# Two attention layers, a sine FFN and a soft mixture of experts on 8 cores: stacks of eight heads by TensorE, fp32 value tiles, maxima negated by GpSimd

## The chip, the cores and the metric

The kernel runs on the 8 cores of one Trainium2 chip. Two cores share one of four batch elements: each computes the whole of both attention layers and the FFN for its 512 tokens and 256 features, and half of the output columns at the end. The cores don't talk to each other. The time is that of the slowest core, in microseconds (us).

## The reference, cut to what matters

```python
# x, ctx: [4, 512, 256]; 16 heads of 16; layernorm without weights
def attention0(x, ctx):            # with a relative bias
    q, k, v = norm(x) @ Wq + bq, ctx @ Wk + bk, ctx @ Wv + bv
    s = q @ k.T / 4 + rel_emb[:, i - j + 124]
    return softmax(s) @ v
x = x + tanh(g_xattn[0]) * attention0(x, ctx)
h = norm(x) @ W1 + b1              # 1024 features
x = x + tanh(g_ffn[0]) * (relu(h + c * sin(theta + 0.1 * h)) @ W2 + b2)
x = x + tanh(g_xattn[1]) * (attention1(norm(x), ctx) @ Wo.T + bo)   # no bias term on the scores
x = x + tanh(g_ffn[1]) * soft_experts(layernorm(x))                 # 16 experts, 16 slots each
```

## The kernel before, in words

The program is four blocks, `attention_layer(0)`, `ffn_layer`, `attention_layer(1)` and `expert_layer`. In each block every engine has its own list of instructions, written out by hand, and runs it in order; semaphores join them, and all engines meet at the end of a block. In what follows SP is the queue that issues the DMAs, PE is TensorE, DVE is VectorE, ACT is ScalarE and POOL is GpSimd.

**Stacks.** Products of queries and keys are wanted with more precision than bf16 gives. A projected unit (128 features, that is 8 heads; key units 0 and 1, query units 2 and 3, in `Projection.UNITS`) is evicted twice by ScalarE (`act_unit`, L158 and L159) and cut into three bf16 parts (`cut_unit`, L165 to L169). `sp_part` (L182) stores the parts in DRAM, each as often as it is needed, and `sp_stacks` (L191) loads them back, so that each head has a stack of 96 rows (6 terms of 16 features). A score tile is then one bf16 product of 96 rows; two further rows take in the negated maximum of each query, so the exponential needs no bias.

**Opening.** DVE and ACT normalize x, PE turns it (L530), the units are projected (L149), the values are projected (L210, with a product of one row for their bias, L211) and cut into bf16 parts in `v`. PE and DVE then take the first seven steps of maxima (`FIRST_STEPS`, L558): a step is two products of 512 keys (L465) and their maximum over the keys (L677 in layer 0, where the bias is added on the way; L682 in layer 1). The maxima of a pair of heads are negated and cut by DVE (`negate`, L688 to L695), turned by PE (L514), copied by ACT (L604) and put into the query stacks by a DMA (`store_neg`, L384). In layer 0 the opening has the reciprocal root of the squares of mu as well (L541, L632), which the experts need, and the phases of the sine.

**Slabs.** The relative bias of a head lies in SBUF as a slab in two parts (L378), of which six fit (`NSLAB`). PE adds it to the scores by two products (L485, L487), DVE to the maxima. In the opening SP issues slabs 0 and 1 early, 2 and 3 behind the first stacks, 4 and 5 last; then the slab of head c + 5 when the scores of head c - 1 are done.

**Loop.** For each head c and key tile kt, PE makes the scores (L480), one or two steps of maxima for head c + 4 and the value products of the tile six tiles back (`LAG`). ACT takes the exponential into `prob` (L592). The exponential is used as its upper 16 bits (a bf16 in place) and a remainder in fp16, which DVE (L702, 28 to 32 tiles of the 64) or POOL (L847) makes; `on_dve` says which. The value product of a tile is four products of the upper part by 49 columns (L506) and four of the remainder by 33 (L508). Four heads at a time are combined: two additions (L258, L262, by POOL), then by DVE the reciprocal (L268), in layer 0 its product with the gate (L271), the multiplication (L276) and in layer 0 the addition to x (L710). In layer 0 the loop also loads and cuts the FFN's weights (L445, L610, L817).

**FFN.** Eight tiles of 128 features go through ACT and DVE (L945 to L1006) and POOL (L1035); PE makes the first products (L910) and, six tiles behind, the y products (L923, 12 for a tile). The key unit 0 of layer 1 is projected here.

Of the kernel before, what the change touches and what calls it, by code (L numbers as in the profile page):

```python
# [22 lines left out]
P = 128  # L23
# [3 lines left out]
H = 16  # L27
# [32 lines left out]
FIRST_STEPS = 2 * AHEAD - 1  # L60
LAG = 6
RING = 2 * NT
SHIFT = 8.0
PAIRS = H // 2
# [9 lines left out]
W_AT = (1, 2, 3, 4, 6, 7, 8, 9)  # L74
W1_AT = 10
CUT_AT = (3, 4, 5, 6, 8, 9, 10, 11)
VECTORS = 4


C_IDENT, C_ANTI, C_EXT = 0, P, 2 * P  # L80
C_LAST = 3 * P
# [5 lines left out]
C_PAIR = C_SCALE + 1  # L87
C_ALL = C_PAIR + P

# [9 lines left out]
def heads(ap):  # L99
    return ap.rearrange("p (h d) -> p h d", h=H)  # L100

# [14 lines left out]
class Projection:  # L116
# [6 lines left out]
    def __init__(self, k):  # L123
# [5 lines left out]
        self.stack_in = [many("pair" + str(n)) for n in range(2)]  # L129
        self.stack_in = list(zip(*self.stack_in))  # L130
# [39 lines left out]

    def sp_part(self, sp, layer, u, n):

        w, c = self.UNITS[u]
        if n == 0:
            self.wait_high(sp, layer, u)
        else:
            sp.wait_ge(self.cut[u], 3 * layer + 1 + n)
        terms = [term for term in range(TERMS) if ORDER[w][term] == n]
        step = terms[1] - terms[0] if len(terms) > 1 else 1
        dst = self.k.spread[w].ap()[c * HC:(c + 1) * HC, :, terms[0]:terms[-1] + 1:step].rearrange("h d n t -> (h d) n t")  # L180
        src = self.k.part[:, u, n, :].unsqueeze(1).to_broadcast([P, len(terms), S])
        sp.dma_start(dst, src).then_inc(self.stored[u], 16)  # L182

    def sp_stacks(self, sp, layer, u, others):

        w, c = self.UNITS[u]
        if not others:
            sp.wait_ge(self.stored[u], (layer + 1) * 3 * 16)
        at = slice(c * HC + 2, (c + 1) * HC) if others else slice(c * HC, c * HC + 2)
# [3 lines left out]
    def pe_wait_stacks(self, pe, layer, d):  # L193

        c, n = divmod(d, HC)
        if n in (0, 2):
            for u in (c, KC + c):
                pe.wait_ge(self.stack_in[u][min(n, 1)], (layer + 1) * 16)

    def vfull(self, t):  # L200
        return self.k.remn[:, 0].bitcast(F32).rearrange("p a (b d) -> p (a b) d", d=D)[:, t, :]

    def vrest(self, t):
        return self.k.remn[:, 1].bitcast(F32).rearrange("p a (b d) -> p (a b) d", d=D)[:, t, :]

    def pe_values(self, pe, layer, t, bank):

        k = self.k
        for kc in range(KC):
            pe.matmul(bank, k.ctxT[:, kc, t * P:t * P + P], k.wt[layer][:, 2, kc, :], start=kc == 0, stop=False)  # L210
        pe.matmul(bank, k.ones[0:1, :], k.bv[0:1, layer, :], start=False, stop=True).then_inc(self.v_made, 1)  # L211

    def act_values(self, act, layer, t, bank):
        act.wait_ge(self.v_made, layer * NT + t // 2 * 2 + 2)
        act.activation(self.vfull(t), bank, ACT.Copy)
# [1254 lines left out]
```

## Time and profile before

| | us |
|---|---|
| runs shown (2) | 341.77, 342.81 |
| median | 342.29 |
| the profiled execution | 342.81 |
| its span (core 1, the slowest of 8) | 340.9 |
| opening 0, to the first exponential | 45.3 |
| loop 0, to the FFN | 104.6 |
| FFN | 41.5 |
| opening 1 | 32.9 |
| loop 1 | 71.7 |
| experts, to the end of the span | 44.9 |

The profile shows every instruction of an engine with its start, its length and what ended the idle time before it. A stage is bounded by the engine that has no idle time in it, or by the chain of waits that runs through several. "Granted clock" is the share of full clock that TensorE was given: 1 is 2.4 GHz, 0.5 is 1.2 GHz, and a value between them is the mean of a stretch that has both. DMAs are issued by the SP queue one after the other and land some us later.

### The profile page before, as it was taken

The page shows a single profiled execution, that of the slowest core. Times are in us where ns is not written, and L with a number is a line of the kernel's source. Part 1 is how long each engine was busy: PE and PEld are TensorE (multiplying, and loading weights), DVE is VectorE, ACT ScalarE, POOL GpSimd, SP SyncE. Part 2 cuts the span into 40 slices and gives each one's busy share as a digit, 9 for nine tenths or more (in the row PEclk, how much of TensorE's full clock was granted, in tenths as well). Part 3 has the DMA queues.
Part 4 walks back from the last instruction along what each step waited for, and adds up shares of the span by engine and source line. Part 5 has one row for each costly group of instructions (what it writes and reads, how often), then busy time and mean ns, then how long its engine had stood idle before and what let it go on. Part 6 is the DMA issues. An engine that isn't in the chain of part 4 may idle for free. (4 is left out here: it accounts for less than half of the span.)

```text
span 340.9 us, 5380 instructions; the slowest of 8 cores (332.9 to 340.9 us)
## 1 busy us (share of the span) xinstructions
PE 261.2 (77%) x1974; PEld 151.5 (44%) x1974; DVE 238.7 (70%) x502; ACT 152.9 (45%) x311; POOL 143.5 (42%) x141
## 2 busy tenths in 40 slices
PE   3699570697968966979867698778756878699895
PEld 1344130253534543636656344224433545456685
DVE  2563940857999698775999720979999999684212
ACT  3364130165552753746864224135654658315410
POOL 5243320255692885505535413226684696100000
PEclk9799785599795998999999969878997877999978
DMA  7767989468596660002300244420000000050000
GB/s 184 157 205 203 274 208 155 144 94 165 92 110 137 79 163 32 4 3 92 92 2 0 92 145 123 128 67 2 1 3 0 2 2 0 2 201 2 0 0 33
DMA packets 21892, 28.99 MB, mean 85 GB/s; under 512 B 2021, under 2 KB 16873, under 8 KB 21738
## 3 DMA queue, kind: packets, MB, share of 16 engines
q1 hardware_dynamic: 21866, 28.64, 35.9%
q8 instruction: 16, 0.26, 0.3%
q14 instruction: 10, 0.08, 0.1%
HBM read 21.92 MB, written 6.65 MB: 84 GB/s over the span
## 5 line engine op out<-in xcount | busy, mean ns | idle before, releaser
L592 ACT ACTIVATE prob<-a_sb 128x512 f32<-128x512 f32 x128 | 74.4, 596 | 85.8 <-PE a_sb L487 57.7
L847 POOL TENSOR_TENSOR remn<-prob 128x512 f16<-128x512 f32 x68 | 77.8, 1158 | 72.6 <-ACT prob L592 72.5
L465 PE MATMUL a_mb<-ks,qs 96*128 96x512 bf16 x128 | 46.2, 448 | 36.6 <-DVE a_mx L677 24.1
L702 DVE TENSOR_TENSOR remn<-prob 128x512 f16<-128x512 f32 x60 | 56.0, 952 | 3.4 <-ACT prob L592 3.2
L480 PE MATMUL a_sb<-qs,ks 98*128 98x512 bf16 x128 | 54.5, 427 | 0.8 <-DMA qs<-a_negT 0.3
L677 DVE CUSTOM_DVE_ANT_0 a_mb<-a_mb,a_slabh 128x512 f32<-128x512 f32 x64 | 42.7, 714 | 11.1 <-issue 10.9
L506 PE MATMUL a_ob<-v,prob 128*128 128x49 bf16 x512 | 45.6, 191 | 4.9 <-DVE remn L702 4.9
L682 DVE TENSOR_REDUCE a_mx<-a_mb 128x2 f32<-128x1024 f32 x32 | 38.4, 1214 | 11.0 <-PE a_mb L465 11.0
L506 PEld LDWEIGHTS a_ob<-v,prob 128*128 128x128 bf16 x512 | 38.7, 102 | 12.8 <-DVE remn L702 6.2
L508 PE MATMUL a_ob<-v,remn 128*128 128x33 bf16 x512 | 43.4, 182 | 0.0
L508 PEld LDWEIGHTS a_ob<-v,remn 128*128 128x128 f16 x512 | 34.4, 100 | 15.8 <-issue 6.3
L485 PE MATMUL a_sb<-a_slabh,anti 128*128 128x256 f32 (+1 forms) x64 | 38.9, 608 | 0.0
L465 PEld LDWEIGHTS a_mb<-ks,qs 96*128 96x128 bf16 x128 | 10.9, 106 | 53.0 <-DVE a_mx L677 26.7
L487 PE MATMUL a_sb<-a_slabl,antih 128*128 128x256 f16 (+1 forms) x64 | 24.9, 389 | 0.0
L165 POOL TENSOR_TENSOR prob<-prob,part 128x512 f32<-128x512 f32 x5 | 6.1, 1212 | 36.2 <-ACT part L159 30.8
L923 PE MATMUL ff_yb<-w2p,ff_hidp 128*128 128x256 f32 x96 | 12.9, 285 | 6.5 <-POOL ff_hidp L1035 5.3
L671 DVE MEMSET a_tick<- 128x1 f32 x32 | 1.9, 59 | 21.8 <-DMA a_slabl<-bias_low 15.5
L1348 PE MATMUL a_mb<-identb 128*128 128x512 bf16 x42 | 11.5, 420 | 5.6 <-POOL identb L824 4.7
L480 PEld LDWEIGHTS a_sb<-qs,ks 98*128 98x128 bf16 x128 | 13.1, 102 | 5.8 <-issue 2.8
L1035 POOL TENSOR_TENSOR ff_hidp<-remn,ff_hidp 128x512 fp32r<-128x512 f32 x8 | 10.5, 1321 | 11.5 <-DVE remn L1005 11.5
L923 PEld LDWEIGHTS ff_yb<-w2p,ff_hidp 128*128 128x128 f32 x96 | 11.8, 188 | 8.0 <-POOL ff_hidp L1035 6.3
L229 POOL TENSOR_TENSOR v<-remn,v 128x256 bf16<-128x256 f32 x8 | 5.5, 717 | 21.2 <-ACT v L225 21.2
(206 smaller groups left out, 453.9 us busy)
## 6 DMA issues: line engine op xcount, KB each, us to landing
a_slabh<-bias_high SPq DMA_DIRECT2D x16, 320.0 KB, 6.7
a_slabl<-bias_low SPq DMA_DIRECT2D x16, 160.0 KB, 8.6
ks<-key_stacks SPq DMA_DIRECT2D x4, 576.0 KB, 5.7
qs<-query_stacks SPq DMA_DIRECT2D x4, 576.0 KB, 7.5
a_work<-in_L_ffn_W SPq DMA_DIRECT2D x8, 256.0 KB, 8.7
wt<-in_L_w SPq DMA_DIRECT2D x7, 256.0 KB, 7.9
key_stacks<-part SPq DMA_DIRECT2D x4, 384.0 KB, 4.4
query_stacks<-part SPq DMA_DIRECT2D x4, 384.0 KB, 5.3
```

Of the source, the lines that this page charges most:

```text
L465: mm = pe.matmul(mbank[step % 2][:, m, :], k.qs[0:KROWS, d, t * P:t * P + P], k.ks[0:KROWS, d, :], start=True, stop=True)
L480: mm = pe.matmul(sbank[n % 2][:, :], k.ks[0:KALL, d, kt * P:kt * P + P], k.qs[0:KALL, d, :], start=True, stop=True)
L485: pe.matmul(sbank[n % 2][:, 0:cols], k.anti[:, :], slabh[:, d % NSLAB, x0:x0 + cols].bitcast(F32R), start=False, stop=True, skip_group_che ...
L487: mm = pe.matmul(sbank[n % 2][:, 0:cols], k.antih[:, :], slabl[:, d % NSLAB, x0:x0 + cols], start=False, stop=True, skip_group_check=True)
L506: pe.matmul(obank[buf][:, qt * 64:qt * 64 + VW], hi(buf, kt, qt), k.v[:, kt, d, :], start=kt == 0 and qt == 0, stop=False, skip_group_chec ...
L508: mm = pe.matmul(obank[buf][:, qt * 64:qt * 64 + VLO], remn[:, buf, kt, qt * P:qt * P + P], k.v[:, kt, d, 0:VLO], start=False, stop=kt == ...
L592: act.activation(prob[:, d % 2, kt, :], sbank[n % 2][:, :], ACT.Exp).then_inc(exp_done, 1)
L677: ins = dve.tensor_tensor_reduce(out=mbank[step % 2][:, m, :], in0=mbank[step % 2][:, m, :], in1=back, scale=1.0, scalar=LOWEST, op0=ALU.a ...
L682: dve.tensor_reduce(mx[:, p % 2, d % 2, 2 * g:2 * g + 2], mbank[step % 2][:, :, :], AX.X, ALU.max)\
L702: dve.tensor_tensor(remn[:, d % 2, kt, :], prob[:, d % 2, kt, :], high[:, d % 2, kt, 1::2], ALU.subtract).then_inc(lo_dve, 1)
L847: pool.tensor_tensor(remn[:, c % 2, kt, :], prob[:, c % 2, kt, :], high[:, c % 2, kt, 1::2], ALU.subtract).then_inc(lo_pool, 1)
L923: last = pe.matmul(y_of(j), hidp[:, hp, u % HR, j * P:j * P + P], k.w2p[:, wp, u, :], start=u == 0 and n == 0 and j % 2 == 0, stop=u == FT ...
```

## The change

- *Stacks.* In layer 0 heads 0 to 7 of both operands, in layer 1 the queries of heads 0 to 3, are stacked by PE: selection matrices (`sel`, made by POOL in opening 0) times the three parts, six products of 512 columns for a pair of heads and one operand (`pe_spread`), evicted as bf16 by ACT or DVE (`act_spread`, `dve_spread`). Four of the eight pairs of layer 0 come in head 0 of the loop. The other heads still go by DRAM. The two rows of ones in `ks` come by a DMA, not by a memset.
- *Order of DMAs.* In layer 0 all six slabs are issued ahead of the stacks; the first loads are in another order, and the bias rows are stored from ACT's queue. The weights of the FFN are loaded and cut one head later.
- *fp32 value tiles.* Key tile 3 of heads 0 to 11 in layer 0 and tiles 1 and 3 of heads 2 to 11 in layer 1 have no remainder: the value product is four fp32 products of `prob` by 17 columns of `v32`. `on_dve` leaves DVE one remainder a head there in layer 0, and one in two heads in layer 1.
- *Maxima.* The opening takes six steps; POOL negates the maxima of all pairs but the first, and PE turns them one tile into the next head.
- *Combination.* DVE does it in three pieces between the tiles; the gate comes in with the addition to x.
- *Values.* The bias of layer 0's values is added to x (POOL, in head 5). Layer 1's values are projected in the FFN, behind two of its passes of y products, and evicted there.
- *mu.* Its squares and their sum move to the end of loop 0, its root into the FFN.
- *Idle products.* `fill` has other counts: 2, 2, 2 and 2 in opening 0, and 14, 3, 3, 6 and 2 in opening 1.

```diff
-FIRST_STEPS = 2 * AHEAD - 1
+FIRST_STEPS = 2 * AHEAD - 2
+WHOLE = ((3,), (1, 3))
+WHOLE_FROM = (0, 2)
-W_AT = (1, 2, 3, 4, 6, 7, 8, 9)
+W_AT = (2, 3, 4, 5, 7, 8, 9, 10)
+NEAR = (8, 4)
...
+    def pe_spread(self, pe, layer, w, p, banks):
+        u = self.UNITS.index((w, 0))
+        pe.wait_ge(self.sel_done, 1 + TERMS * (2 if w == KEY else 1))
+        self.wait_high(pe, layer, u)
+        for n in range(3):
+            if n:
+                pe.wait_ge(self.cut[u], 3 * layer + 1 + n)
+            for m in range(2):
+                last = pe.matmul(banks[m][0:KROWS, :],
+                                 self.k.sel[w][:, p, n, m, :, :].rearrange("p d n -> p (d n)"),
+                                 self.k.part[:, u, n, :], start=n == 0, stop=n == 2)
+        last.then_inc(self.spread_made, 1)
...
+    def act_spread(self, act, layer, w, p, banks, heads_taken):
+        self.wait_spread(act, layer, w, p)
+        for m in heads_taken:
+            act.activation(self.k.stacks[w][0:KROWS, 2 * p + m, :], banks[m][0:KROWS, :], ACT.Copy)\
+                .then_inc(self.spread_act, 1)
...
+    def is_whole(d, kt):
+        return kt in WHOLE[layer] and WHOLE_FROM[layer] <= d < H - AHEAD
...
                     sp.wait_ge(ext_stored, 32)
-                    for d in range(2):
+                    for d in range(NSLAB):
                         load_slab(d)
-                    store_parts(0)
-                    load_stacks(0, 0)
...
+                    for qt in range(NT if whole else 0):
+                        mm = pe.matmul(obank[buf][:, qt * 64:qt * 64 + 1 + DH], prob[:, buf, kt, qt * P:qt * P + P],
+                                       k.v32[:, WHOLE[layer].index(kt), d, :], start=False, stop=kt == NT - 1,
+                                       skip_group_check=True)
...
+                    spread(QUERY, 0)
+                    pr.pe_unit(pe, layer, 1, unit_bank[1][:, :], k.ctxT)
+                    spread(KEY, 0)
+                    k.fill(pe, sbank[1][:, :], 2)
+                    first_maxima(0)
...
+                pe.wait_ge(pr.v_high, (layer + 1) * NT)
                 for c in range(H + 2):
...
+                        if biased and c == 0:
+                            pr.wait_spread_out(pe, layer, *NEXT_SPREADS[j])
+                            spread(*NEXT_SPREADS[j + 1])
+                        if j == 0 and negates(c - 1):
...
+                            turn_neg((c - 1) // 2 + 1)
...
+                        if combines(c, 3) not in (None, GROUPS - 1) and kt >= 1:
+                            combine(combines(c, 3), kt - 1)
...
                 for c in range(H):
+                    if negates(c) and c > 0:
+                        negate(c // 2 + 1)
                     for kt in range(NT):
+                        if c == 0 and kt == 2:
+                            negate(1)
-                        if not on_dve(c, kt):
+                        if on_pool(c, kt):
...
+                    if f in (FT, FT + 1):
+                        pe.wait_ge(mixed, f - HB + 1)
+                        pe.wait_ge(k.bv_in, 16)
+                        for t in range(2 * (f - FT), 2 * (f - FT) + 2):
+                            pr.pe_values(pe, 1, t, hb[f % HB][:, t % 2 * D:t % 2 * D + D])
```

## Rows read from the trace of the kernel before

**Rows 1.** The slowest core: span and mean granted clock.

```profile
core 1: 340.9 us, clock 0.885
```

**Rows 2.** Busy time by stretch: us, PE, PEld, DVE, ACT, POOL; clock, DMA share, GB/s.

```profile
45.30:69.60 24.30, 10.89 (x53) 5.02 (x52) 10.95 (x34) 4.91 (x10) 4.58 (x5) 0.65 0.76 159
69.60:126.80 57.20, 47.79 (x495) 27.12 (x493) 47.94 (x126) 30.21 (x63) 38.27 (x36) 0.91 0.72 124
126.80:149.50 22.70, 17.80 (x222) 10.48 (x220) 18.20 (x41) 13.53 (x28) 10.18 (x9) 0.92 0.05 15
191.40:224.30 32.90, 26.78 (x84) 11.72 (x85) 15.46 (x27) 9.89 (x24) 11.49 (x14) 0.82 0.49 144
224.30:278.30 54.00, 40.73 (x448) 21.07 (x446) 52.48 (x63) 30.75 (x65) 35.99 (x33) 0.86 0.01 2
```

**Rows 3.** Timeline of heads 0 to 2 of loop 0 (start, length, engine, line).

```profile
51.38 3.28 SPq L378 DMA_DIRECT2D a_slabl<-bias_low  x1
...
61.23 0.06 DVE L671 MEMSET a_tick<- 128x1 f32 x1 [12.15 <-DMA a_slabl<-bias_low]
...
69.59 0.60 ACT L592 ACTIVATE prob<-a_sb 128x512 f32<-128x512 f32 x1 [0.35 <-PE a_sb L487]
```

**Rows 4.** Timeline of opening 0.

```profile
15.92 1.98 PE L149 MATMUL a_sb<-a_work,wt 128*128 128x512 f32 x4 [0.78 <-DVE a_work L752]
...
31.51 0.69 DVE L677 CUSTOM_DVE_ANT_0 a_mb<-a_mb,a_slabh 128x512 f32<-128x512 f32 x1 [8.81 <-issue]
```

**Rows 5.** Timeline of TensorE in a head of loop 0 at full clock.

```profile
111.53 0.38 PE L480 MATMUL a_sb<-qs,ks 98*128 98x512 bf16 x1
...
115.60 0.38 PE L480 MATMUL a_sb<-qs,ks 98*128 98x512 bf16 x1
```

**Rows 6.** Timeline of loop 0 at a negation and a combination.

```profile
92.16 1.07 DVE L688 TENSOR_SCALAR a_negf<-a_mx 128x8 f32<-128x8 f32 x1
...
99.90 1.22 DVE L276 TENSOR_TENSOR co_out<-co_whole,co_rec 128x256 f32<-128x256 f32 x1
...
103.67 1.03 PE L465 MATMUL a_mb<-ks,qs 96*128 96x512 bf16 x2 [3.82 <-DVE a_mx L677]
```

**Rows 7.** Timeline of a bf16 value tile; below it experts' fp32 products in the chain.

```profile
246.25 0.19 PE L506 MATMUL a_ob<-v,prob 128*128 128x49 bf16 x1
...
246.45 0.38 PE L480 MATMUL a_sb<-qs,ks 98*128 98x512 bf16 x1
...
246.67 0.19 PE L506 MATMUL a_ob<-v,prob 128*128 128x49 bf16 x1
...
326.86 0.81 PE m_bank L1182 x8
...
328.30 1.65 PE m_bank L1182 x8
```

**Rows 8.** The page: costliest groups (busy, mean ns | idle before), last a DMA's landing.

```profile
L702 DVE TENSOR_TENSOR remn<-prob 128x512 f16<-128x512 f32 x60 | 56.0, 952 | 3.4 <-ACT prob L592 3.2
...
L677 DVE CUSTOM_DVE_ANT_0 a_mb<-a_mb,a_slabh 128x512 f32<-128x512 f32 x64 | 42.7, 714 | 11.1 <-issue 10.9
...
a_slabl<-bias_low SPq DMA_DIRECT2D x16, 160.0 KB, 8.6
```

**Rows 9.** Timeline of opening 1.

```profile
197.10 6.20 PE L149 MATMUL a_sb<-a_work,wt 128*128 128x512 f32 x8 [0.78 <-DVE a_work L752]
...
212.81 4.62 DVE L682 TENSOR_REDUCE a_mx<-a_mb 128x2 f32<-128x1024 f32 x4 [8.71 <-PE a_mb L465]
```

**Rows 10.** Timeline of TensorE: y products in the FFN, value products in opening 1.

```profile
176.91 1.67 PE L923 MATMUL ff_yb<-w2p,ff_hidp 128*128 128x256 f32 x12 [1.38 <-POOL ff_hidp L1035]
...
184.80 3.06 PE L923 MATMUL ff_yb<-w2p,ff_hidp 128*128 128x256 f32 x24 [0.17 <-POOL ff_hidp L1035]
...
206.41 1.13 PE L210 MATMUL a_ob<-wt,ctxT 128*128 128x256 f32 x4
...
208.10 1.13 PE L210 MATMUL a_ob<-wt,ctxT 128*128 128x256 f32 x4
```

More of the change, by code:

```diff
@@ L169, in cut_unit, with first_stored @@
         eng.tensor_tensor(part[:, u, 2, :], self.rest(u), part[:, u, 1, :], ALU.subtract).then_inc(self.cut[u], 1)
+    def first_stored(self, layer, u):
+        return NEAR[layer] if u == KC or u == 0 and layer == 0 else 0
     def sp_part(self, sp, layer, u, n):
@@ L186, in sp_stacks @@
         w, c = self.UNITS[u]
-        if not others:
-            sp.wait_ge(self.stored[u], (layer + 1) * 3 * 16)
-        at = slice(c * HC + 2, (c + 1) * HC) if others else slice(c * HC, c * HC + 2)
+        if c == 0:
+            first, last = self.first_stored(layer, u), HC
+        else:
+            first, last = (2, HC) if others else (0, 2)
+        sp.wait_ge(self.stored[u], (layer + 1 if c else 1) * 3 * 16)
+        at = slice(c * HC + first, c * HC + last)
         src = self.k.spread[w].ap()[at].rearrange("h d n t -> (d n) h t")
@@ L195, in pe_wait_stacks @@
         c, n = divmod(d, HC)
-        if n in (0, 2):
+        if layer == 0 and d == 0:
+            pe.wait_ge(self.spread_act, 3)
+        elif layer == 0 and d == 1:
+            self.wait_spread_out(pe, layer, KEY, 0)
+        elif d < NEAR[layer]:
+            if d == 0:
+                pe.wait_ge(self.stack_in[0][1], 16)
+            if d % 2 == 0:
+                self.wait_spread_out(pe, layer, QUERY, d // 2)
+        elif d == NEAR[layer] and not c:
+            pe.wait_ge(self.stack_in[KC][1], 16)
+        elif c and n in (0, 2):
@@ L332, in negates @@
     def negates(c):
-        return c % 2 == 0 and c + 2 < H
+        return c >= 0 and c % 2 == 0 and c + 2 < H
     def combines(c, behind):
@@ L645, in _ @@
                             exp(c, kt)
+                        if biased and c == 0 and kt in (0, 2):
+                            for t in range(kt, kt + 2):
+                                pr.act_mid(act, layer, t)
+                        if biased and c == 0:
+                            take_spread(*NEXT_SPREADS[kt + 1], (0, 1))
+                        if kt == 0 and negates(c - 1):
+                            copy_neg((c - 1) // 2 + 1)
                         if kt == 2 and c >= 2:
@@ L665, in maxima @@
                     dve.wait_ge(max_made, max0 + step + 1)
+                    if p >= 2 and step % 4 == 0:
+                        dve.wait_ge(neg_cut, 3 * (pair0 + p - 2) + 1)
                     if biased:
@@ L780, in _ @@
                     if step == 3:
-                        negate(0)
-                        for t in range(NT):
-                            pr.dve_values(dve, layer, t)
+                        negate_first()
                 def finish_coefficients():
@@ L888, in _ @@
                     pr.sp_part(sp, 1, 0, n)
-                for n in range(2):
-                    pr.sp_stacks(sp, 1, 0, n)
+                pr.sp_stacks(sp, 1, 0, 1)
             @block.tensor
@@ L959, in _ @@
                             .then_inc(relu_done, 1)
+                for n in range(2):
+                    pr.act_values(act, 1, n, hb[(FT + n) % HB][:, :])
                 k.warm(act, ACT.Sqrt)
@@ L1036, in _ @@
                                        ALU.subtract).then_inc(low_done, 1)
+                pool.wait_ge(low_done, FT)
+                for t in range(NT):
+                    pr.rest_values(pool, 1, t)
 def expert_layer(k, a, out):
```

486 lines of the change are left out of this document (311 added, 175 removed).

## The prediction, made before the changed kernel ran

> **What bounds the kernel now.** I read the cores first [rows 1]: the slowest, core 1, spans 340.9 us, and the profiled execution took 342.81, so 1.9 us lie outside the span. I work on core 1 and against 342.81; the two runs shown have their median at 342.29, 0.5 us lower, and I take that off at the end. Then I cut the span where a stage changes (the ScalarE rows of `exp` give the heads) [rows 2]. The first exponential of loop 0 starts at 45.3, that of head 2 at 69.6, of head 12 at 126.8; the loop's last work ends at 149.5. Opening 1 runs from 191.4 to 224.3, its loop to 278.3 for head 12. The reader is to see two things there: between 45.3 and 69.6 no engine is half busy, and in loop 1 (224.3 to 278.3) VectorE is busy 52.48 of 54.0 us while TensorE is at 40.73 and its granted clock only 0.86.
>
> Four places bound the time. (a) Opening 0: the stacks of keys and queries go out to DRAM and back, and VectorE, done with its cuts, has waited 8.81 us when it takes the first maximum at 31.51 [rows 4]. (b) Heads 0 to 2: the slabs of heads 4 and 5 are issued last, the last at 51.38 for 3.28 us, behind stacks of later heads, and VectorE waits 12.15 us for them, to 61.23; since the queues are in order, everything stands, and head 2 starts at 69.59 [rows 3]. (c) Heads 2 to 12 of loop 0: 57.2 us for ten heads, 5.7 each, though the timeline of TensorE has a stretch where TensorE runs without a gap at full clock, 4.07 us from one head's product to the same product of the next (111.53 to 115.60) [rows 5]. The rest is VectorE: a negation of 8 columns that takes 1.07 us, a combination whose multiplication alone takes 1.22, after which TensorE has stood 3.82 us and comes back at half clock (two maxima products in 1.03 us) [rows 6]. (d) Opening 1, where the queries make the same trip, VectorE has waited 8.71 us when it takes the first maximum at 212.81 [rows 9], and the first exponential is at 224.3.
>
> **Opening 0 and heads 0 to 2.** Removed: the trip of the stacks of heads 0 to 7, the squares of mu, the bias products, one of seven steps of maxima. Added: per pair and operand six selection products of 512 columns, at 0.22 us each (a score product of 512 columns from 246.45 to the next product at 246.67 [rows 7]) 1.3 us, and two evictions that I put at the 0.60 us of an exponential [rows 3]; five small steps in POOL's selections lie in front of a need 5 us later. Worked along the chain: the query unit's products, which started at 15.92 behind the key unit's and took 1.98 [rows 4], now come first; I put their end near 18 and the key unit's near 20 (estimates, with the loads in the new order), ScalarE's two evictions and VectorE's three cuts each (about 1.8 us) until about 23, stacks of the first key pair near 27 against 31.5 before. Then TensorE, ScalarE and VectorE take turns: step 3 ends near 34.3, the negated maxima are stored near 36, but the four value products (1.13 us each, without the bias product [rows 10]) and the last eviction of values end near 40.7, and loop 0 waits for that eviction. First exponential at 41.5 instead of 45.3: 3.8 us gained. In head 0 stand four more selections, each waiting for the eviction of the one before: 4 x (1.3 + 1.2 + about 0.3) = 11.2 us, so head 1 starts near 53 and head 2, after the store of its maxima, near 57.2, against 24.3 us for these two heads before: 8.6 gained. All six slabs are now issued ahead of the later stacks, so (b) goes. What is late next is the slab of head 6: SP issues it behind `store_neg(1)`, near 55, and a low slab lands 8.6 us after its issue in the median [rows 8]; VectorE may stand there 2 to 6 us. Term: -12.4 us; bounds -4 (each turn of the chain 0.5 us longer) and -16.
>
> **Loop 0, heads 2 to 12.** One tile in four is now multiplied as fp32. A bf16 tile is eight products, 0.21 us in all at full clock (the value products from 246.25 to the score product at 246.45) [rows 7]. No row has four fp32 products of 17 columns; the nearest are those of the experts' first layer, 128x128 weights and 32 columns: four products (eight records) in 0.81 us at full clock and 1.65 at half [rows 7]. The next group of four needs 0.92 with its neighbour; I take 0.92, so +0.71 a tile. Bounds: +0.6 and +1.44. TensorE's head at full clock is then 4.07 + 0.71 = 4.78, and TensorE is the bound. VectorE has four maxima of 0.71, one remainder of 0.95 (the mean of its row) [rows 8] and a quarter of a combination, 4.4 us at most: it fits. GpSimd is busy 3.8 us a head now [rows 2]; it gives up half a remainder and takes half a negation a head, so it stays under the bound, except in head 5, where four additions of a bias are put in (2.8 us, covered by the lag of six tiles in part). Ten heads x 4.78 = 47.8, and I leave 4.0 of the old 16.5 us of stalls in: 51.8 against 57.2, -5.4. If no stall is left, -9.4; if all are, +7.
>
> A rule of the Trainium skill speaks against this part: in TensorE: Matmul & The Clock Gate, section Weight-path perf modes, weights of 128 columns are loaded fast unless they are fp32. By counting products (four for eight) one would make the tile cheaper than 0.21 us and the sum some 25 us better; the rows say 0.81 against 0.21 [rows 7], and by that rule, the trace agrees.
>
> **Heads 12 to the end of loop 0.** No fp32 tile, the gate's multiplication and the negations gone, the combination in pieces: before, the stretch had 22.7 us [rows 2]. TensorE's head without maxima is 4.07 - 0.88 = 3.2 us; I take 3.6 a head, 4.6 for the tail as it was and 0.4 for the maximum of mu, which now stands at the end: 19.4 against 22.7, -3.3; bounds 0 and -5.
>
> **FFN.** TensorE has four value tiles put between its passes of y products: 1.69 us each (from 206.41 to 208.10 with the bias product between) [rows 10], 6.8 in all. A pass takes 1.67 and had 1.38 of idle time ahead of it (the one at 176.91), and the last two end at 187.9 [rows 10]. The values come behind the pass that ends at 175.5 (one pace of 3.06 before that of 176.91): 175.5 + 6.8 + five passes of 1.67 = 190.7, 2.8 us later. Evictions and remainders of values run beside it. Term +2.8; bounds 0 and +6.
>
> **Opening 1.** The values are gone from it, the queries of heads 0 to 3 come by selection: the query units' products start at 197.10 as before, and the two together took 6.20 us, part of it at half clock [rows 9]; if the idle products hold the clock, the first is done at 199 (1.98 at full clock [rows 4]), its evictions at 200.4, the cuts at 202.2, the stack at 203.7, against a first maximum at 212.81 [rows 9]. Four steps of maxima (the row has four in 4.62 us [rows 9]), negation, store and landing take the rest, to about 213 against 224.3: -11; bounds -6 and -14. The 14 idle products ahead take 3.0 us at full clock and are hidden by the norm, at half clock 6.0 and then 2.6 us stand out.
>
> **Loop 1.** Two tiles in four as fp32 from head 2 to 11: TensorE's head is 4 x 0.22 + 2 x 0.44 + 2 x 0.21 + 2 x 0.92 = 4.0 us; VectorE's falls to two steps of 1.16, half a remainder and a quarter of a combination, 3.3. The negation leaves VectorE here too. Two heads at 4.2 and ten at 4.05: 48.9 against 54.0 [rows 2], -5.1; bounds +4 and -7. Four last heads and the experts as before, 0.
>
> Sum: -12.4 - 5.4 - 3.3 + 2.8 - 11 - 5.1 = -34.4; 342.8 - 34.4 = 308.4, less 0.5: 308 us.
>
> **The rivals.** (1) The stalls stay and the fp32 products come on top: loop 0 needs 57.2 + 7.1 = 64.3 for ten heads (+12.5 on my sum), loop 1 its 54.0 (+5): 325 us. For it speaks that the average head has 1.65 us more than the packed one, in many pieces; against it, that the two largest, negation and whole combination, are edited. (2) The openings give half: selections and evictions in turn are a chain of some 16 handovers, and TensorE may do it at half clock (its windows of openings have 0.65 and 0.82 [rows 2]): +12, 320 us. (3) Slabs pace loop 0: the low one lands 8.6 us after its issue in the median [rows 8], and it is issued one head (4.8) ahead of its need. VectorE then waits 3.8 us a head; covered up to about one head's slack, because TensorE needs that maximum only a head later. Uncovered it is 9 x 3.8 = 34: 342 us, no change. (4) Slower: TensorE, now the bound, falls to half clock in the loops. There a head costs twice, 4.78 more in loop 0 and 4.0 in loop 1, 88 us over twenty heads. The clock of 0.91 and 0.86 in the windows [rows 2] already stands for 18 and 28% of the time at half. From a further 39% on the 34 us are eaten; at 50% the time is 352. Against it: the half-clock stretches follow stands of TensorE (3.82 us [rows 6]), and a TensorE that is the bound doesn't stand. The page named above has, in its section A second HAM failure mode, that small idles between groups of products can make the clock swing; this is what would do it here.
>
> **Chances.** Forecast 0.58 (with all stalls gone it reaches to 298); rival 1 0.17, rival 2 0.15, rival 3 0.06, rival 4 0.04. The range of the forecast itself is 298 to 318; rivals 1 and 2 widen it to 297 to 325. A measurement of this kernel can tell about 2% from no change, 6.8 us: faster 0.93, same 0.04, slower 0.03.
>
> **What would show it.** Right: first `exp` of head 0 near 41 and of head 2 near 57; no wait of VectorE for a slab over 6 us; the fp32 products of a tile in 0.8 to 1.0 us; TensorE over 90% busy in heads 2 to 12 of both loops with VectorE below it; first `exp` of opening 1 some 22 us after its start; the FFN 3 us longer. Wrong: head lengths over 5.5 us in loop 0, a granted clock under 0.8 in the loops, TensorE waiting for ScalarE's evictions of stacks in opening 0, or a tile of four products over 1.3 us.

## The result, and the profile after

Over all executions the kernel before has its median at 343.36 us (12), the changed one at 318.91 us (13, from 313.01 to 356.36). Some executions are slower because the cores of a die have a lower clock, so ratios are taken over the others alone (a kernel with too few of these has only its median here): 0.9171, 95% interval 0.9104 to 0.9238. 343.36 x 0.9171 = 314.9 us, 28 us less. I had said 308, range 297 to 325.

The profiled execution took 319.72 us. First its cores, as in [rows 1]; columns: core, span, mean granted clock.

```profile
core: us from the first to the last instruction, mean granted TensorE clock
...
core 1: 304.7 us, clock 0.938
...
core 5: 299.8 us, clock 0.954
core 6: 317.9 us, clock 0.864
core 7: 312.8 us, clock 0.865
```

Cores 6 and 7 had a lower clock of 0.81 from 20 to 178 us, with one break, so I compare core 1 with core 1 of before: 340.9 to 304.7, 36.2 us. The windows of core 1 between the first exponentials of the heads, the columns as in [rows 2]:

```profile
39.90:54.80 14.90, 13.92 (x79) 6.88 (x78) 9.87 (x32) 10.07 (x22) 7.87 (x12) 1.00 0.33 91
54.80:110.50 55.70, 53.20 (x495) 34.28 (x493) 38.90 (x115) 31.35 (x65) 37.97 (x49) 0.91 0.66 152
...
171.00:194.50 23.50, 19.33 (x78) 8.00 (x77) 15.51 (x29) 8.96 (x18) 11.24 (x14) 0.98 0.40 113
194.50:243.40 48.90, 47.77 (x451) 32.04 (x450) 38.71 (x38) 32.23 (x65) 28.39 (x43) 0.87 0.10 28
```

The reader is to see that TensorE is now busy in 53.20 of 55.70 us of loop 0 and 47.77 of 48.90 of loop 1, where VectorE was at 52.48 of 54.00 [rows 2]; and that in loop 0 its clock is 0.91 all the same. By stage, on core 1:

| stage | before | forecast | after |
|---|---|---|---|
| start to first exp of head 2 | 69.6 | 57.2 | 54.8 |
| loop 0, heads 2 to 12 | 57.2 | 51.8 | 55.7 |
| head 12 to the start of opening 1 | 64.6 | 64.1 | 62.9 |
| opening 1 | 32.9 | 22 | 21.1 |
| loop 1, heads 0 to 12 | 54.0 | 48.9 | 48.9 |
| last heads and experts | 62.6 | 62.6 | 61.3 |
| sum | 340.9 | 306.6 | 304.7 |

(The third row goes to TensorE's first idle product of opening 1, 191.42 before and 173.37 after, so its forecast is -3.3 and +2.8 together.)

Core 1 is not like the other cores in the second row. Before, its 57.2 us for heads 2 to 12 of loop 0 were the longest of the eight; the other seven took 50.2 to 54.4, and the median of all was 51.5. After, the median is 54.8. In the median core these ten heads have grown by 3 us. What loop 0 gains comes behind them: from head 12 to head 15 it is 11.2 us in the median where it was 17.1. Core 7 of before, heads 2 to 12:

```profile
67.20:117.40 50.20, 45.33 (x495) 26.19 (x493) 48.59 (x125) 30.30 (x63) 37.97 (x34) 0.93 0.55 137
```
Opening 1 and its first exponential, on TensorE and ScalarE:

```profile
173.37 3.18 PE L1569 MATMUL a_mb<-identb 128*128 128x512 bf16 x14 [0.95 <-PEq L1093]
176.77 1.09 PE L659 MATMUL a_mb<-const,a_work 128*128 128x128 f32 x8 [0.22 <-DVE a_work L925]
...
178.65 3.70 PE L161 MATMUL a_sb<-a_work,wt 128*128 128x512 f32 x8
```

```profile
194.55 0.60 ACT L746 ACTIVATE prob<-a_sb 128x512 f32<-128x512 f32 x1 [2.69 <-PE a_sb L594]
```

The 14 idle products take 3.18 us, and 0.22 us after their end the normalised x is there. The two units' products need 3.70 us, not 6.20 [rows 9].

What is left in loop 0 stands in the waits of heads 2 to 12 (total, times, longest), in the timeline of VectorE, and in that of SP:

```profile
DVE a_tick L845 <- DMA a_slabl<-bias_low: 10.7, 4, 5.1
DVE a_mb L851 <- issue: 6.1, 4, 2.7
...
PE a_mb L579 <- DVE a_mx L851: 2.5, 2, 1.8
```

```profile
69.20 0.06 DVE L845 MEMSET a_tick<- 128x1 f32 x1 [5.05 <-DMA a_slabl<-bias_low]
```

```profile
61.61 0.53 SPq L500 DMA_DIRECT2D a_slabl<-bias_low  x1
...
63.98 0.84 SPq L500 DMA_DIRECT2D a_slabl<-bias_low  x1
64.86 0.58 SPq L556 DMA_DIRECT2D a_work<-in_L_ffn_W  x1
72.50 0.62 SPq L506 DMA_DIRECT2D qs<-a_negT  x1
```

VectorE waits four times for a low slab, 10.7 us in all, once for 5.05 us until 69.20; the two low slabs before that were issued at 61.61 and 63.98, behind each of them stands 256 KB of FFN weights, and a low slab lands 6.8 us after its issue in the median (core 3). TensorE stood behind it twice (2.5 us), and its clock was at half from 71 to 81 us: head 6 began 9.3 us after head 5, while most heads without a stand took 4.3 to 4.9 (forecast 4.78).

A late slab isn't the only thing that stops TensorE in loop 0. Core 0 lost as much in head 7 (9.4 us), and there TensorE waited for GpSimd:

```profile
81.09 2.79 POOL L1056 TENSOR_TENSOR x<-x,vectors 128x256 f32<-128x256 f32 x4
...
87.02 0.20 POOL L1032 TENSOR_SCALAR a_negf<-a_mx 128x8 f32<-128x8 f32 x1
...
87.93 0.22 PE L637 MATMUL a_ob<-identb,a_neg 128*16 128x128 bf16 x1 [1.88 <-POOL a_neg L1040]
```

GpSimd makes the four bias additions of head 5, then cuts a weight and adds for the combination, and comes to the negation only at 87.02. TensorE stands 1.88 us, and its clock is at half for 6.8 us from 88.7 on.

### The profile page after: what moved, and what is told of

Read it like the earlier page. It is cut to its first block and busy times, and to the rows that moved or that the text cites. A ratio compares the mean times of both kernels' runs of the same rounds, so it can differ in the third digit from the quotient of the medians.

```text
span 317.9 us, 5467 instructions; the slowest of 8 cores (299.8 to 317.9 us)
## 1 busy us (share of the span) xinstructions
PE 284.5 (89%) x2002; PEld 183.2 (58%) x2002; DVE 207.5 (65%) x435; ACT 164.8 (52%) x325; POOL 143.8 (45%) x191
## 5 line engine op out<-in xcount | busy, mean ns | idle before, releaser
L1051 POOL TENSOR_TENSOR remn<-prob 128x512 f16<-128x512 f32 x52 | 57.3, 1105 | 59.9 <-ACT prob L746 59.8
L594 PE MATMUL a_sb<-qs,ks 98*128 98x512 bf16 x128 | 54.4, 426 | 2.6 <-ACT v L315 1.5
L856 DVE TENSOR_REDUCE a_mx<-a_mb 128x2 f32<-128x1024 f32 x32 | 38.5, 1219 | 11.3 <-PE a_mb L579 11.2
L875 DVE TENSOR_TENSOR remn<-prob 128x512 f16<-128x512 f32 x44 | 39.3, 906 | 8.3 <-ACT prob L746 8.0
L625 PEld LDWEIGHTS a_ob<-v,prob 128*128 128x128 f32 x256 | 37.5, 212 | 0.6
L629 PE MATMUL a_ob<-v,prob 128*128 128x49 bf16 x384 | 34.0, 192 | 1.6 <-DVE remn L875 1.6
L625 PE MATMUL a_ob<-v,prob 128*128 128x17 f32 x256 | 34.3, 268 | 0.0
L629 PEld LDWEIGHTS a_ob<-v,prob 128*128 128x128 bf16 x384 | 29.3, 102 | 8.6 <-issue 3.7
L631 PEld LDWEIGHTS a_ob<-v,remn 128*128 128x128 f16 x384 | 26.0, 101 | 13.1 <-issue 9.8
L631 PE MATMUL a_ob<-v,remn 128*128 128x33 bf16 x384 | 32.1, 182 | 0.0
L594 PEld LDWEIGHTS a_sb<-qs,ks 98*128 98x128 bf16 x128 | 15.9, 125 | 6.0 <-ACT v L315 1.9
L601 PEld LDWEIGHTS a_sb<-a_slabl,antih 128*128 128x128 f16 x64 | 6.9, 107 | 17.1 <-issue 17.1
```

The lines of the kernel that those rows point to most:

```text
L594: mm = pe.matmul(sbank[n % 2][:, :], k.ks[0:KALL, d, kt * P:kt * P + P], k.qs[0:KALL, d, :], start=True, stop=True)
L601: mm = pe.matmul(sbank[n % 2][:, 0:cols], k.antih[:, :], slabl[:, d % NSLAB, x0:x0 + cols], start=False, stop=True, skip_group_check=True)
L625: mm = pe.matmul(obank[buf][:, qt * 64:qt * 64 + 1 + DH], prob[:, buf, kt, qt * P:qt * P + P], k.v32[:, WHOLE[layer].index(kt), d, :], sta ...
L629: pe.matmul(obank[buf][:, qt * 64:qt * 64 + VW], hi(buf, kt, qt), k.v[:, kt, d, :], start=kt == 0 and qt == 0, stop=False, skip_group_chec ...
L631: mm = pe.matmul(obank[buf][:, qt * 64:qt * 64 + VLO], remn[:, buf, kt, qt * P:qt * P + P], k.v[:, kt, d, 0:VLO], start=False, stop=kt == ...
L856: dve.tensor_reduce(mx[:, p % 2, d % 2, 2 * g:2 * g + 2], mbank[step % 2][:, :, :], AX.X, ALU.max)\
```

## The experiments

"Stage" is the time from head to head by the first exponentials, and "median" that of a stage over the 8 cores of the profiled execution. I call the stretch of heads 2 to 12 in loop 0 "stage 0", that of heads 0 to 12 in loop 1 "stage 1". The kernel before has 51.5 and 53.1. In its two profiled executions the changed kernel has 54.8 and 53.5 in stage 0, and 48.3 and 48.7 in stage 1.

**The changed kernel again**, unedited.

> The changed kernel itself, beside its variants on one chip. Expected ratio to before 0.91 to 0.93, first exponential of loop 0 near 40 us on cores whose clock rises early and near 46 on those where it rises late, loop 1 heads at 3.9 us. If the clock of 0.81 on two cores in loop 0 belongs to the kernel and not to one execution, some core shows it again.

319.4 us (315.1 to 322.4, 4 executions) beside 343.6 of before. What was new is the first exponential of the 8 cores: 38.3 to 42.1 on four, 45.2 to 46.6 on four (two of eight were late in the first execution). The opening has two lengths, some 6 us apart, with no core between 42.1 and 45.2, and a late core starts everything behind it late.

The two executions also show what stops stage 0. Of the 14 cores that never had the clock of 0.81, ten fell to half clock there: six at a wait of TensorE for a maximum, for whose slab VectorE had waited 3.5 to 5.9 us, and four at the wait for GpSimd's negation. The stands themselves were 1.5 to 3.3 us, the half clock 3.4 to 10.2. Four cores stood 1.0 to 2.0 us and kept full clock; they took 50.8 to 51.9 us.

**No fp32 tile.**

```diff
-WHOLE = ((3,), (1, 3))
+WHOLE = ((), ())
```

> No fp32 value tiles in either loop; remainders go back to VectorE and GpSimd. Theory (TensorE's fp32 tiles buy VectorE's relief): loop 1 goes back from 4.9 us per 1.25 heads, that is from 3.9 to about 4.4 us a head, +5 us; loop 0 stays within 2 us (TensorE 4.07 a head, VectorE about 4.9); total +3 to +7 against the changed kernel. Rival (the fp32 products make TensorE so busy that its clock is held down and the gain is lost): loop 0 shorter by 7 us, total 3 to 10 us less, no clock of 0.81.

324.71 us, ratio to before 0.9448 (0.9351 to 0.9545): the fp32 tiles are worth 5 us by the medians (319.4 above) and 9.5 by the ratios (0.9448 less 0.9171). Stage 0 57.0, stage 1 49.2. Loop 1, which has 20 of the 30 tiles, hardly asks for them alone.

**fp32 tiles in loop 1 alone** (`WHOLE = ((), (1, 3))`).

> fp32 value tiles in loop 1 only. Theory: loop 1 as in the changed kernel (heads 3.9 us), loop 0 between -3 and +3 us: the 0.7 us a head that TensorE gives up are taken by VectorE's half remainder more. Rival (fp32 tiles of loop 0 cost their 12 x 0.7 us in full, nothing pays them back): -8 us.

321.71 us, ratio 0.9353 (0.9239 to 0.9468); stage 0 55.0, stage 1 48.1. The interval overlaps that of no fp32 tile, so no share of this gain is shown for either loop by the time.

**Two fp32 tiles a head in loop 0.**

```diff
-WHOLE = ((3,), (1, 3))
+WHOLE = ((1, 3), (1, 3))
```

> Two fp32 tiles a head in loop 0 instead of one. Theory (TensorE is the bound of loop 0): +0.7 us in each of 12 heads, +8 us, heads of 5.4 us at full clock. Rival (loop 0 is bound by slabs and other waits, TensorE's products fit into them): 0 to +3 us.

328.2 us in the median of 5 (317 to 342), with no ratio. The profile tells more. Stage 0 is 54.2 to 55.8 on all cores, where the changed kernel has 50.8 to 56.3 on cores 0 to 5. Window of stage 0 on core 4 of this kernel:

```profile
53.80:107.90 54.10, 53.99 (x495) 38.70 (x493) 35.13 (x113) 31.95 (x65) 31.33 (x42) 1.00 0.62 154
```

and on the best core of the changed kernel (core 5), and on core 0 of the kernel with all three edits undone (below), which has no fp32 tile and the same other products:

```profile
53.10:103.90 50.80, 48.87 (x495) 31.98 (x493) 37.08 (x111) 31.19 (x65) 38.81 (x49) 1.00 0.70 165
```

```profile
54.10:105.40 51.30, 43.59 (x495) 25.32 (x493) 47.41 (x124) 31.54 (x65) 40.97 (x38) 1.00 0.67 164
```

All three are at clock 1.00. TensorE is busy 43.59, 48.87 and 53.99 us for none, ten and twenty tiles, so ten tiles cost 5.3 and 5.1 us, some 0.52 each. The heads in which TensorE has no gap say a little more: from head 2 to head 3 it takes 4.07 us with no tile, 4.67 with one and 5.28 with two, on every core at full clock, so 0.60 a tile. (Ten such heads would be 40.7 us, not 43.59; the stage has stands, and its busy time is not a clean price.) The rows of core 5 bear out the 0.60: from the start of an fp32 tile to the next product it is 0.81 us, against 0.21 for a bf16 tile.

```profile
58.96 0.96 PE L625 MATMUL a_ob<-v,prob 128*128 128x17 f32 x8
59.77 0.38 PE L594 MATMUL a_sb<-qs,ks 98*128 98x512 bf16 x1
```

Either is below the 0.71 of my sum. With twenty, TensorE works without a stop and at full clock, and the stage is its busy time; with ten, most cores lose what they gain to stands and half clock.

**Idle products from the start.** TensorE multiplies `ones` before the constants are there.

```diff
+                    pe.wait_ge(ones_done, 1)
+                    for _ in range(6):
+                        pe.matmul(mbank[1][:, 1, :], k.ones[:, :],
+                                  k.ones[:, :].unsqueeze(1).to_broadcast([P, S // P, P]), start=True, stop=True)
```

> Six idle fp32 products of 512 columns on the tile of ones at the start of opening 0, from about 1 us on, ahead of the wait for the identity. In the runs so far the first exponential of loop 0 came at 38 to 40 us on the cores whose granted clock was 1 before about 16 us, and at 45 to 47 on those where it rose at 22 or fell again. Theory (that spread of 7 us is the clock of the opening, and the slowest core is nearly always one of the late ones): all cores at 38 to 41, the time 5 to 7 us less. Rival (the spread comes from loads or the shared memory): no change in the spread.

315.29 us (312.2 to 320.2, 6 executions), ratio 0.9185 (0.9095 to 0.9274): the changed kernel's own ratio within the intervals. Six cores now begin at 37.9 to 41.1, two still at 46.3 and 47.4. So the clock is not what splits the opening. The late core 2 shows what does; its GpSimd and VectorE:

```profile
9.76 2.04 POOL L248 MEMSET sel<- 128x2304 f32 x1
11.88 5.32 POOL L252 TENSOR_SCALAR sel<-const 128x128 bf16<-128x128 f32 x12
16.89 1.58 POOL L1014 MEMSET a_slabh<- 128x1536 f32 x1
```

```profile
9.38 2.57 DVE L929 TENSOR_SCALAR a_work<-x,a_mv,a_rstd 128x256 f32<-128x256 f32 x2
12.01 6.49 DVE L936 TENSOR_SCALAR a_tcount<-const 128x8 f32<-128x8 f32 x1
...
19.35 0.69 DVE L945 COPY a_work<-a_mb 128x512 f32<-128x512 f32 x1
```

and the early core 1:

```profile
10.32 1.92 DVE L936 TENSOR_SCALAR a_tcount<-const 128x8 f32<-128x8 f32 x1
```

An instruction of 8 columns stands 6.49 us, until GpSimd's run of 14 instructions ends at 18.47, and behind it stands the copy of the turned x, for which TensorE waits 6.22 us. What decides is when that instruction starts. On core 2 the clearing of `sel` (9.76 to 11.80) holds up the normalisation of x just before it (2.57 us for two, where core 1 needs 0.73), so it starts at 12.01, behind the first of the 12 writes (11.88), and stands until the run is over. On core 1 it starts at 10.32 in the clearing and ends with it. The ten profiled executions with this opening (80 cores) all read so: on 42 cores it starts behind the first write and takes 5.98 to 6.70 us; on the 38 others it starts in the clearing and takes 1.91 or 1.92, or ahead of it and takes 0.30 or 0.31. All 42 have their first exponential at 44.6 us or later, and of the 38 all but two (in the kernel with seven slabs, below) at 42.1 or earlier. How many of the eight are late is chance, two to seven in an execution.

The Trainium skill (SBUF — State Buffer, section Who interferes with whom) states that GpSimd and VectorE, in VectorE's two-port modes, share a port pair under an exclusive lock, which one of them has for a whole instruction. The trace agrees in that VectorE stands while GpSimd works, and not in the extent: it stands through 12 of GpSimd's instructions and the clearing behind them, and on core 1 four small instructions of VectorE (0.17 to 0.27 us) run beside the same writes.

**Seven slabs.** `NSLAB` 6 to 7.

> Seven slabs instead of six, so the slab of a head is issued one head earlier. Theory (VectorE's waits for slabs, 6 to 11 us in heads 2 to 12, set off the stalls of loop 0 and the fall of the clock behind them): heads 2 to 12 take 49 to 50 us instead of 51 to 56, the wait for slabs is gone, time 3 to 5 us less. Rival (the waits lie in VectorE's slack; the stalls come from TensorE and ScalarE): 0 to 1 us.

318.8 us, ratio 0.9319 (0.9192 to 0.9447), no gain. VectorE's waits for slabs are gone from stage 0; on three cores it is 50.9 to 52.0 us. On core 3 it is 63.4, and there TensorE waits:

```profile
PE a_sb L594 <- DMA qs<-a_negT: 6.1, 1, 6.1
```

for the 4 KB of negated maxima, which stand in SP's queue with the slabs. Core 6 has the same wait (4.8 us) and takes 59.5. The wait for GpSimd's negation, 1.5 us, is on six cores, and cores 0, 1, 3 and 7 fall to half clock behind it. Cores 4 and 5 had the clock of 0.81 through the stage and took 56.5.

**All negations by VectorE**; GpSimd's `negate` becomes `negate_dve` in VectorE's loop.

> Maxima negated by VectorE again, at its old places, in both loops. Theory (the fp32 tiles turned out to be worth little in loop 1, 0.5 us in heads 0 to 12; what shortened it from 53 to 48.7 is the negation's leaving VectorE, six pairs at 1 to 1.5 us): loop 1's heads 0 to 12 take 51 to 53 us and loop 0's heads 2 to 12 go up by 2 to 4; time +5 to +8. Rival (the pieces of the combination did it): under +2.

325.8 us in the median of 5 (320.7 to 357.5), with no ratio; stage 0 54.4, stage 1 48.9. GpSimd can no longer be late with a negation here, and stage 0 is not shorter: on all eight cores TensorE now stands 0.9 to 2.7 us for a maximum of VectorE's.

**The combination in one go.**

```diff
-                        if combines(c, 3) not in (None, GROUPS - 1) and kt >= 1:
-                            combine(combines(c, 3), kt - 1)
+                    if combines(c, 3) not in (None, GROUPS - 1):
+                        for piece in range(3):
+                            combine(combines(c, 3), piece)
```

> The combination of four heads by VectorE at one place behind a head's tiles instead of three pieces between them. Theory as for the kernel with VectorE's negation: 0 to +2 us. Rival (a whole combination holds back a maximum long enough for TensorE to stand and its clock to fall, as in the kernel before): +2 us at each of three places in either loop, +5 to +10.

319.8 us in the median of 4 (313.6 to 332.8), with no ratio; stage 0 55.4, stage 1 48.6. Neither of these two nor the fp32 tiles brings loop 1 back to the 53.1 us of before.

**All three undone together.**

> The changed kernel with no fp32 value tile in either loop, all negations by VectorE and each combination in one go behind its head: three undoings together, each of which left heads 0 to 12 of loop 1 at 48.6 to 49.2 us against 48.3 us in the changed kernel and 53.1 us in the kernel before. Theory (the three reliefs overlap: each alone is covered by the others): heads 0 to 12 of loop 1 at 52 to 54 us, loop 0 heads 2 to 12 at 57 to 60 us, time 330 to 336 us. Rival (loop 1 is faster for what is left: the stack loads, the slabs issued earlier or the order of the combine's additions): loop 1 at 49 to 50 us, time 322 to 327 us.

331.95 us (330.0 to 334.3), ratio 0.9736 (0.9656 to 0.9816). Stage 1 is 53.9: the theory held there. Its window on core 0 has VectorE at the bound again, as before; only the granted clock is lower, 0.72 where [rows 2] has 0.86:

```profile
193.70:247.50 53.80, 46.42 (x450) 22.52 (x448) 52.24 (x63) 30.89 (x64) 36.19 (x33) 0.72 0.08 25
```

Stage 0 came out otherwise than expected: 50.9 to 52.3 us on five cores and 57.5 to 63.7 on three, 52.0 in the median instead of 57 to 60, which is the 51.5 of before. What the three give in loop 0 comes in heads 12 to 15 (14.1 against 11.2 us in the median; 17.1 before).

**Early slabs alone**, in the kernel before.

```diff
-                    for d in range(2):
+                    for d in range(NSLAB):
                         load_slab(d)
```

(the two later pairs of calls go away).

> The kernel before with all six slabs of a layer issued in its opening, ahead of the stores of the parts (there two are issued first, two behind the query stacks, two behind the opening), and nothing else. Theory (the early slabs alone take the stall away in heads 0 to 2): head 0 to head 2 from 21.6 us to 15 to 16 us in the median, the first exp no more than 2 us later, the time 335 to 338 us against 343 us. Rival 1 (the slabs only move the stores back): the first exp 4 to 6 us later and the time 341 to 344 us. Rival 2 (head 2 waits for something else than its slab): the stage stays at 20 to 22 us and the time within 1 us of before.

340.94 us, ratio 0.998 (0.9929 to 1.0032), no change: the time is just below rival 1's. The stage from head 0 to head 2 falls from 21.6 to 9.1 us, further than any theory said, but the first exponential moves from 47.3 to 55.9. On core 1 the first maximum now stands at 40.91, against 31.51 [rows 4]:

```profile
40.91 0.69 DVE L672 CUSTOM_DVE_ANT_0 a_mb<-a_mb,a_slabh 128x512 f32<-128x512 f32 x1 [19.75 <-issue]
```

The stacks of the first heads are behind the slabs in the same queue and land later. In the changed kernel the slabs can be early because TensorE makes the first stacks.

**A quiet opening, and the store on another queue.** Two edits on the kernel with idle products from the start. GpSimd clears the selections while it waits for the constants and writes them once x is normalised, ScalarE copies both halves of the turned x; and ScalarE issues the store of the negated maxima.

```diff
+                    pool.memset(k.sel_flat, 0.0).then_inc(pr.sel_done, 1)
+                    pool.memset(slabh[:, :, SLAB_USED:SLAB], 0.0).then_inc(keys_done, 1)
                     pool.wait_ge(ident_in, 16)
...
+                    act.wait_ge(turned, KC)
+                    act.activation(hT[:, 1, :], mbank[0][:, 1, :], ACT.Copy).then_inc(turn_taken, 1)
...
+                    act.wait_ge(neg_copied, pair0 + p + 1)
+                    act.dma_start(k.qs[KROWS:KALL, 2 * p:2 * p + 2, :], negT[:, p % 2, :]).then_inc(neg_in[p % 2], 16)
```

> The changed kernel with the idle first products from 1 us, plus two edits. First: in the opening GpSimd clears the selections while it waits for the constants, writes their 12 parts only when x is normalised, and ScalarE copies both halves of hT. In the runs so far each core whose first exp came at 45 to 47 us had one VectorE instruction of 128x8 elements that stood 5.98 to 6.50 us beside those 12 writes, and no core with its first exp at 38 to 42 us had it. Theory (the writes lock VectorE out, and the hT copy queues behind it): with the copy on ScalarE all 8 cores have their first exp at 37 to 42 us, even where VectorE still stands for 5 us. Rival (the long instruction only goes along with something else, such as a late constant): the cores stay split into 38 to 41 and 45 to 47 us. Second: the 4 KB store of the negated maxima is issued from ScalarE's own queue, behind no slab. Theory (it is the wait of loop 0 in heads 2 to 12): median of that stage from 54.0 us down to 51 to 52.5 us. Rival (the landing is slow whatever the queue, or the other waits take its place): 53.5 to 55 us. The time by both theories: 308 to 312 us; by both rivals 315 to 318 us.

The first part held: the 8 cores have their first exponential at 36.0 to 37.4 us, where each of the changed kernel's two profiled executions had a core at 46.5 or later. VectorE and GpSimd on core 0:

```profile
9.18 0.29 DVE L933 TENSOR_SCALAR a_tcount<-const 128x8 f32<-128x8 f32 x1
...
9.74 0.31 DVE L935 SCALAR_TENSOR_TENSOR a_rem<-a_twhole,const 128x8 f32<-128x8 f32 x1
```

```profile
9.73 5.34 POOL L252 TENSOR_SCALAR sel<-const 128x128 bf16<-128x128 f32 x12
```

The 12 writes take the same 5.34 us, but now start behind that instruction, and nothing of VectorE stands beside them; in this kernel and the next it takes 0.29 or 0.30 us on all 16 cores. What a copy on ScalarE gives beside that, this run does not tell. The second part fell: stage 0 rose from 54.0 to 59.6 us, and TensorE now waits for these very stores, 7.0 us on core 0, where core 1 of the changed kernel had no such wait:

```profile
PE a_sb L586 <- DMA qs<-a_negT: 7.0, 4, 4.3
```

The time was 319.17 us in the profiled execution and 340.2 in the median of 5. A queue of its own did not let the 4 KB pass by the slabs under way. Each issue also takes 0.62 us of ScalarE's queue.

**The same with seven slabs.**

> As the run before, and a ring of seven slabs instead of six. With seven slabs and the store on SP, VectorE's waits for slabs in loop 0 had gone and TensorE's waits for the store of the negated maxima had come in their place. Theory (these two are the whole surplus of loop 0): heads 2 to 12 at 50 to 51.5 us in the median, another 1 to 2 us below six slabs with the same store. Rival (the transfers of the stretch share the 16 engines, so that relief of one is paid by another): within 0.7 us of six slabs.

350.1 us in the median of 6 (330.6 to 362.9); stage 0 60.6. Two cores did in loop 1 what my rival 4 described. Core 4 (columns as above):

```profile
204.00:211.00 7.00, 6.63 (x87) 4.59 (x85) 5.46 (x6) 5.37 (x12) 4.72 (x10) 0.97 0.01 3
211.00:280.00 69.00, 69.00 (x446) 50.58 (x446) 30.09 (x35) 30.19 (x62) 23.32 (x34) 0.51 0.01 1
280.00:332.00 52.00, 44.28 (x273) 32.10 (x273) 22.22 (x58) 14.91 (x36) 2.22 (x4) 0.89 0.11 39
```

The clock fell at 211.3 and stayed at half for 68.3 us, though TensorE's rows are busy in all of them; stage 1 took 74.4 us instead of 49. Just before it fell TensorE had stood 0.37 us (to 208.4) and begun the first fp32 tile of the loop (208.7); the last ended at 273.8, and the clock rose at 279.5. Core 7 reads the same: first tile 218.3, fall 220.9, last tile 283.4, rise 289.2. The other six cores run the same products at full clock for most of the loop.

## Why the prediction was right or wrong

**Opening 0 and heads 0 to 2: the mechanism right, its spread over the cores missed.** On core 1 the chain came as worked out: first exponential at 39.9 (forecast 41.5), head 1 11.0 us later (11.2 forecast), head 2 at 54.8 (57.2). The 12.15 us for slabs are gone, the longest wait for one is 5.1 (2 to 6 forecast). The experiment with early slabs alone adds why both edits are needed. What failed is the sentence "five small steps in POOL's selections lie in front of a need 5 us later": I looked only at who needs the selections and not at who works beside the writing of them. It costs 6 to 7 us on the cores it hits, and in the execution of 315.14 us a late one (core 2, 313.3) sets the time.

**Loop 0, heads 2 to 12: bound right, the gain not there.** I forecast -5.4; it was -1.5 on core 1 and +3 in the median. TensorE is the bound (53.20 of 55.70), and a head without a gap takes 4.67 us, under my 4.78, because an fp32 tile costs 0.60 more than a bf16 one and not 0.71 (0.81 for the tile, as in [rows 7], where I took 0.92). Two steps failed. The first is the start: I read 57.2 us and 16.5 us of stalls off core 1, the longest of eight; the median had 51.5, so there was less to win. The second is "I leave 4.0 of the old 16.5 us of stalls in". The fastest core has 4.1 (50.8 less ten heads of 4.67), but on most cores a stand is followed by half clock, and the median is 54 to 55. The stands come from two terms. Late slabs are one: rival 3 was half right, since a slab 3.5 us late or more stops TensorE (head 5 takes 7.4 to 10.8 us on the six cores hit, 3.9 to 4.9 on the other eight), once and not nine times; shorter waits cost nothing, as core 5 shows with 10.7 us of them (the longest 2.9) at full clock. The other is GpSimd, where I wrote that its additions in head 5 are "covered by the lag of six tiles in part" and put nothing in the sum: the negation behind them is late, and head 7 takes 6.4 to 7.0 us where the clock holds and 9.3 to 9.7 where it falls. Rival 1, that fp32 products only come on top, fell: without them the time is 5 to 9.5 us longer.

**Heads 12 to the end, and the FFN.** Forecast -0.5 together, measured -1.7: the loop's last work ends 19.6 us behind head 12 (19.4 forecast), and the FFN is 1.4 us longer (2.8 forecast). **Opening 1.** -11 forecast, -11.8 measured; the 14 idle products were hidden at full clock as said, so rival 2 fell there. No run takes the selections or the moved values away alone, so how the 11.8 us divide between them is not shown. **Loop 1.** 48.9 forecast and measured on core 1, but not for one reason: fp32 tiles, negations and combination each change it by under 1 us alone and by 5.6 together. VectorE was at the bound with 52.48 of 54.00 us, and with any two of the three in place the stage stays at 49.2 us or less.

**The sum.** -34.4 forecast, -36.2 on core 1, -28 in the time of the slowest core; the medians of the eight spans are 338.5 and 306.5, 32 apart. That core 1 came so near the forecast is in part luck: opening 0 gave 2.4 us more than forecast, loop 0 3.9 less. Before, core 1 was the slowest and all spans lay within 332.9 to 340.9. After, cores 0 to 5 of the profiled execution have 299.8 to 308.8, and in an execution of 315.14 us they lie from 299.7 to 313.3. Late openings and half-clock stretches fall on some cores, and of eight cores one is nearly always hit. A sum worked out on one core says nothing of that.

**Rival 4.** I gave TensorE at half clock in the loops 0.04 and argued that "a TensorE that is the bound doesn't stand". The window of 69.00 busy us at 0.51 refutes the argument: half clock outlasted work without any stand. The two traced cores have a mean clock of 0.854 and 0.844; single cores of 0.83 to 0.86 are in most executions of the last two kernels, so it seems frequent there. Two of the 13 executions of the changed kernel took 352.7 and 356.4 us, with cores at a mean clock of 0.74 to 0.76; they have no trace. A core with the third clock value below for 150 us had a mean of 0.864, so 0.74 to 0.76 is lower than that or the long half clock alone has made it; it may be both. What starts the long half clock stays open, and so does why the last two kernels fall into it more often: the store by ScalarE, its 0.62 us in ScalarE's order, or the earlier opening can be behind it, and no run parts them.

Open as well: what paces the slabs. Seven slabs, or another queue for the small store, only moved the wait. A kernel that takes bytes out of heads 2 to 8 wasn't tried, nor one with the bias additions elsewhere than in head 5.

## What to carry to other kernels

When several edits relieve one engine, undo them together as well as one at a time: each alone was worth under 1 us in loop 1, the three 5.6. Read the same window on all eight cores, before the forecast and after it; a stage of the slowest core can be the worst of eight, and then its gain is partly not there. The cores at clock 1.00 give the price of the work, and the spread between cores is what the slowest pays. Before filler work is put in a gap of GpSimd, look at what VectorE has to do in that gap.

## What the runs showed of the hardware

- A VectorE instruction of 128x8 that started behind the first of GpSimd's 12 small writes stood to the end of the run, 5.98 to 6.70 us on 42 cores. Started in the clearing ahead of them it took 1.91 or 1.92 us, and ahead of both 0.30; with clearing and writes moved it took 0.29 or 0.30 on 16 cores of 16.
- TensorE was held at 1.2 GHz for 68 us while its rows show it busy without a gap.
- The granted clock has a third value, so that not every value between 0.5 and 1 is a mean of the two: 0.81 on both cores 4 and 5 of the kernel with seven slabs, with stage 0 at 56.5 us and TensorE's same work at 56.2 busy us instead of 48.8:

```profile
57.70:114.20 56.50, 56.19 (x495) 35.96 (x493) 38.66 (x117) 31.29 (x66) 38.00 (x48) 0.81 0.51 141
```

  The Trainium skill (TensorE: Matmul & The Clock Gate, section Seeing it yourself) describes a limiter that takes a whole die to 13/16 of the clock when several of its cores run dense products, 0.8125. The trace agrees in the value, not in the extent: the other two cores of that die had 0.91 and 0.94 over the same stage, made of full and half clock alone, and in the changed kernel cores 6 and 7 had it without 4 and 5 (mean clock 0.864 and 0.865 against 0.939 and 0.954). The change is not its cause: cores 6 and 7 of the kernel before had it too, from 294 us on. Here the measurement decides: it came to pairs of cores.
- A 4 KB transfer issued on a queue of its own beside slabs of 320 and 160 KB kept TensorE waiting up to 4.3 us.
